# Six layers of local attention: another order of instructions on each engine

**Profile.** How to read it: one execution, slowest core, us unless ns; L and a number is a source line. 1 busy time by engine, 2 the same in 40 slices (tenths; PEclk the granted TensorE clock), 3 DMA queues, 4 the chain that set the end, 5 groups by cost and what they waited for, 6 DMA issues and landing times. The chain is left out here.

```text
span 901.2 us, 16857 instructions; the slowest of 8 cores (893.9 to 901.2 us)
## 1 busy us (share of the span) xinstructions
PE 738.1 (82%) x6229; PEld 506.2 (56%) x6229; DVE 672.9 (75%) x1360; ACT 545.0 (60%) x1270; POOL 426.1 (47%) x432
## 2 busy tenths in 40 slices
PE   6977888898888888897989898778885868698884
PEld 4834565566546745664566466546674656144462
DVE  3649986997799589959886898236699647889545
ACT  3226866687677677667766687346762537156632
POOL 1716764674476367726762675040997081700000
PEclk9899999999999999999999999879895887599996
DMA  8211100320131014101500110020201001100000
GB/s 242 90 32 42 43 2 23 96 90 1 43 124 42 2 42 134 34 1 42 166 2 1 41 43 2 14 81 0 77 1 42 6 4 52 39 4 2 1 1 12
DMA packets 18594, 38.67 MB, mean 43 GB/s; under 512 B 6216, under 2 KB 12360, under 8 KB 16464
## 3 DMA queue, kind: packets, MB, share of 16 engines
q1 hardware_dynamic: 18512, 37.59, 14.5%
HBM read 24.21 MB, written 0.26 MB: 27 GB/s over the span
## 5 line engine op out<-in xcount | busy, mean ns | idle before, releaser
L1018 POOL TENSOR_TENSOR wb_work<-wb_work,wb_tab 128x256 f32<-128x256 f32 x192 | 171.4, 913 | 112.9 <-DVE wb_work L945 112.4
L761 PE MATMUL bank<-wb_w_qkv,wb_ysh 128*128 128x512 f32 x192 | 105.9, 641 | 1.5 <-DVE wb_work L945 1.0
L1029 POOL TENSOR_TENSOR wb_pr<-wb_pr,wb_den 128x512 f32<-128x512 f32 x48 | 55.9, 1164 | 85.9 <-DVE wb_den L974 85.9
L767 PE MATMUL bank<-ident,wb_work 128*128 128x128 f32 x384 | 60.7, 282 | 23.5 <-POOL wb_work L1023 13.5
L945 DVE TENSOR_TENSOR wb_work<-bank,wb_rn 128x512 f32<-128x512 f32 x96 | 65.8, 685 | 16.5 <-ACT wb_rn L863 16.5
L937 DVE TENSOR_REDUCE wb_ss<-wb_work 128x8 f32<-128x512 f32 x96 | 65.0, 677 | 17.6 <-ACT wb_work L857 17.6
L952 DVE TENSOR_TENSOR wb_work<-wb_work,wb_tab 128x512 f32<-128x512 f32 x96 | 73.1, 761 | 1.7 <-issue 0.2
L767 PEld LDWEIGHTS bank<-ident,wb_work 128*128 128x128 f32 x384 | 42.8, 141 | 52.2 <-POOL wb_work L1023 24.9
L857 ACT ACTIVATE wb_work<-bank 128x512 f32<-128x512 f32 x96 | 56.5, 590 | 24.2 <-PE bank L761 23.3
L1023 POOL TENSOR_TENSOR wb_work<-wb_work 128x512 f32<-128x512 f32 x48 | 64.1, 1335 | 9.8 <-DVE wb_work L952 3.8
L780 PE MATMUL bank<-wb_w_qkv,wb_ysh 128*128 128x512 f32 x96 | 55.0, 657 | 15.5 <-DVE wb_ysh L999 9.6
(11 more groups left out here) (478 smaller groups left out, 1854.8 us busy)
## 6 DMA issues: line engine op xcount, KB each, us to landing
wb_w_qkv<-in_L_ffn_Wqkv SPq DMA_DIRECT2D x6, 1536.0 KB, 9.6
wb_vs<-wb_v SPq DMA_DIRECT2D x12, 768.0 KB, 5.2
wb_w_o<-in_wb_wo SPq DMA_DIRECT2D x6, 512.0 KB, 10.1
wb_w<-in_L_ffn_W SPq DMA_DIRECT2D x6, 341.0 KB, 10.3
wb_vs<-wb_v SPq DMA_DIRECT2D x12, 128.0 KB, 5.3
wb_w<-in_wb_w SPq DMA_DIRECT2D x6, 192.0 KB, 10.1
sk_operands<-sk_PQ SPq DMA_DIRECT2D x2, 512.0 KB, 5.3
wb_scales<-in_wb_scales SPq DMA_DIRECT2D x6, 128.0 KB, 3.9
```

The lines of the kernel that those rows point to most:

```text
L761: e.matmul(self.B[n % 2][:, :], self.ysh[:, 128 * t:128 * t + 128], w.w_qkv[:, l % 2, f:f + 512], start=True, stop=True).then_inc(self.qk. ...
L767: m = e.transpose(self.B[2][:, 128 * y:128 * y + 128], self.ra[:, n % 2, 2 * y:2 * y + 2, :].rearrange("p a b -> p (a b)"), g.ident[:, :])
L1018: a = e.tensor_tensor(rb[:, :, o:o + 32], hat[:, :, s:s + 32], tab[:, l % 2, 2 * j + 1, t:t + 1, o:o + 32].to_broadcast([128, 8, 32]), ALU ...
```

**Old kernel.**

| what | us |
|---|---|
| time, median of 2 runs | 902.44 |
| profiled execution, its own time | 902.97 |
| its span, slowest core (core 0) | 901.2 |
| spans of the 8 cores | 893.9 to 901.2 |
| TensorE busy | 738.1 (82%) |
| VectorE busy | 672.9 (75%) |
| ScalarE busy | 545.0 (60%) |
| GpSimd busy | 426.1 (47%) |

**Computes.**

```python
def rot(x, s): return x * cos * s + rotate_half(x) * sin * s
def attn_layer(x, Wqkv, qs, ksc, Wo):
    q, k, v = jnp.split(x @ Wqkv, 3, -1)          # 16 heads of 64
    q, k = l2norm(q) * qs, l2norm(k) * ksc
    q, k = rot(q, scale), rot(k, 1.0 / scale)
    out = local_attention(q, k, v)                # window 32 and the one before it
    return out @ Wo
def ffn_layer(x, g, bln, W1, b1, W2, b2):
    mu = x.mean(-1, keepdims=True)
    var = ((x - mu) ** 2).mean(-1, keepdims=True)
    xn = (x - mu) / jnp.sqrt(var + 1e-05) * g + bln
    a, gate = jnp.split(xn @ W1 + b1, 2, -1)
    return a * jax.nn.gelu(gate, approximate=False) @ W2 + b2
for i in range(6):
    x = attn_layer(shift_tokens(x), ...) + x
    x = ffn_layer(shift_tokens(x), ...) + x
```

**Change tried.** Only the table of beats is changed. No instruction, size, buffer or wait is added or taken away; the places of instructions in the queues change. By these numbers, the sum of squares of the next part stands ahead of the cosine product of this one on VectorE (before, behind it); the second turn, on TensorE, of the layer norm's variance stands earlier; and the inverse deviation of stream 1's layer norm stands ahead of the first turned copy of stream 0's next layer on ScalarE.

```diff
@@ WINDOW_BEATS
-    "period": 56.6, "lag": 19.1, "part": 2.62, "qk": 4.18, "square": 0.47, "ss": 1.67, "rnorm": 2.31, "hat": 3.3,
-    "cos": 3.93, "sin": 4.35, "rot": 5.33, "turn": 6.67, "turned": 6.92, "values": -0.04, "next_values": 2.67, "v_copy": 1.25, "unit0": 11.59,
-    "unit1": 14.97, "unit2": 21.35, "unit3": 26.33, "max": 1.52, "exp": 3.11, "sum": 4.24, "norm": 4.77, "p_turn": 6.4, "p_copy": 7.06,
-    "av": 8.89, "o_copy": 9.64, "out0": 33.35, "out1": 37.67, "ffn": 40.41, "centre": 0.45, "y1": -7.16, "ln_square": 1.38, "var": 4.63,
-    "rstd": 4.86, "ln_norm": 6.53, "up": 7.3, "gelu": 8.26, "gated": 9.29, "down": 10.11, "y2": 14.65, "table": -19.49, "move": 12.21,
+    "period": 56.96, "lag": 19.05, "part": 2.65, "qk": 3.68, "square": 0.74, "ss": 1.9, "rnorm": 2.32, "hat": 3.57, "cos": 5.17,
+    "sin": 6.34, "rot": 5.87, "turn": 6.27, "turned": 7.44, "values": 0.23, "next_values": 2.38, "v_copy": 2.33, "unit0": 10.93,
+    "unit1": 15.2, "unit2": 21.25, "unit3": 26.39, "max": 1.92, "exp": 2.89, "sum": 3.24, "norm": 6.26, "p_turn": 6.2, "p_copy": 7.22,
+    "av": 8.69, "o_copy": 10.69, "out0": 33.01, "out1": 38.03, "ffn": 39.93, "centre": 0.58, "y1": -33.58, "ln_square": 1.61, "var": 2.67,
+    "rstd": 5.16, "ln_norm": 6.05, "up": 8.11, "gelu": 9.86, "gated": 9.53, "down": 9.8, "y2": 14.63, "table": -16.77, "move": 15.95,
```

**Estimate beforehand.** Chains across engines, with VectorE in front of a wait, were taken to set the pace. Gains of 12 and 3 us gave 902 - 15 = 887 us, rounded up to 889 us for new waits; range 868 to 908 us.

**Outcome.** Change in run time: -3.3%.

The kernel takes 873.49 us, the median of 9 runs, against 902.95 us before (8 runs): a ratio of 0.9671, with a 95% interval of 0.9657 to 0.9685, or 29.5 us less. In some executions the cores of one die run at a lower granted clock (0.82 against 0.94 in one of the kernel after); the medians are over all executions, while every ratio and, in the table of the experiments, every gain leaves those slow ones out, by which this gain is 29.3 us. In the profiled executions the cores' spans went from 893.9–901.2 us to 866.6–871.6 us.

A forecast was written before the change was run, and what follows sets the result against it.

The forecast's parts named there:

- What bounds the stage: Six layers: no engine is full and none free; chains across engines, with VectorE in front of a wait, set the pace.
- The cosine term: Layer beginnings, VectorE: sum of squares ahead of cosine product saves about 0.6 us per even part, 29 at most; 12 taken.
- The layer norm term: Layer norm's variance and inverse deviation, earlier in two queues: half a microsecond per layer, 3 us more.
- Nothing is removed otherwise: most other beats move without changing neighbours.: All other moved beats: no further gain counted; the forecast is only rounded up a little for new waits in order.
- The way to the slower side: VectorE stops for unready squares and exponentials: 0.25 us for each of 96 parts, 24 us, 926 us; over 2% slower 0.08.

**Why the prediction had the right sign and half the size.**

**The main cause.** The kernel became 29.5 us faster chiefly because VectorE takes the next part's sum of squares and its clamp ahead of this part's cosine product. With that alone moved, the kernel gained 11.9 us, more than any other part tried on the old order; with that alone taken out of the finished change, it took 916.15 us, slower than before, and even its cores that kept a granted clock of 0.925 or more spanned 906.6 us at the longest, 35 us more than the longest of the finished kernel. But the cosine move is not the whole. The layer norm and the end of the feed-forward, with the norm's square moved as the change moves it, gave 5.8 us more beside it, and everything else of the change 11.6 us more.

**What bounds the stage: right in kind.** The prediction said that no engine is full and that chains between the engines set the pace. A layer went from 85.4 to 80.5 us with the same instructions.

**The cosine term: right by its total, not by its parts; that is luck.** The prediction counted 0.6 us for 48 even parts, let the odd parts keep their 3.40 us from one normalisation product (hat) to the next, took a good third to a half, and came to 12 us; alone, the move gave 11.9 us. The parts went otherwise. At the beginning of a layer, with the cosine products alone moved, it was 2.03 instead of 3.22 us behind the even part, a saving twice as large as the one counted, and 4.67 instead of 3.40 us behind the odd one, since VectorE then stood 1.37 us in front of its rotary sum for GpSimd's sine products. The prediction had read such a wait already in the kernel before; there the rotary sum followed the clamp at once, and it was the clamp that took 0.67 us. It took the wait for the inverse norm from the idle time of one row, 16.5 us. The larger wait was not in idle time. The clamp of the sum of squares, 128x8, takes 0.17 us by itself and took 0.54 us on the mean; the 35.9 us above its shortest were counted as busy. All 71 long ones ended when a GpSimd instruction ended. In the old order hat, cosine product, sum of squares and clamp followed one another while GpSimd, released by the hat, ran its sine products; the clamp came in the middle of them, and the inverse norm behind it waited. In the new order the clamp comes sooner, and the two sine products, without the cosine product beside them, took 1.41 instead of 1.92 us. The time above the clamp's shortest was 24.6 us with the cosine products alone moved and 9.4 us in the finished change, and VectorE's total busy time fell by 30.7 us. This is read from the traces; no run took the sine products away from GpSimd, so its share of the 29.5 us by itself isn't measured.

**The layer norm term: too small.** The prediction gave it 3 us. Beside the cosine products it measured 5.8 us. That it is a gain at all hangs on a detail that the prediction didn't name: the variance product may only stand early in TensorE's queue if its square stands early in ScalarE's. Without that one exchange the same places turned 17.7 us of gain into 0.7 us, as TensorE stood 1.69 us for the square, its granted clock was 0.57 of full speed over the next 4 us, and stream 0's inverse deviation came 2.9 us later.

**The step that failed: "Nothing is removed otherwise: most other beats move without changing neighbours."** This term was put at nothing and measured 11.6 us: that is what the finished change gains (29.3 us) beyond the kernel with only the cosine products, the layer norm with its square and the end of the feed-forward moved (17.7 us). The reason given for it was wrong as well. By the two tables of beats, 82 pairs of pieces change their order in a layer, and 53 of these hold no cosine product; the softmax's sum, for one, went ahead of the next sum of squares and cosine product, and its exponential ahead of a square and of an inverse norm. So 12, 3 and 0 us were forecast, and 11.9, 5.8 and 11.6 us measured, each on top of the ones before it. What the 11.6 us are made of stays open. With the cosine products less far back in the finished change 3.7 us were lost, with overlapping intervals. The softmax's sum, exponential and copy gave 3.0 us beside the cosine products, and 20.9 us were lost with them put behind again in the finished change; but both kernels also changed the order of pairs that the change leaves alone (in the second, an exponential stood behind a copy of 1.2 us), and so neither number is the worth of the softmax's places. The projections and the copies of the values and of the attention's output, which change places too, were not tried.

**The terms don't add.** The cosine products are worth 11.9 us in the old order and 35 us or more in the new one. A sum of terms, each read from the old trace, can't show this.

**The way to the slower side didn't come.** It held that the sum of squares and the softmax sum, both earlier, would stop VectorE for squares and exponentials, for 24 us. The wait for squares did grow, from 17.6 to 26.3 us, and that for exponentials from 9.1 to 9.8 us, 9 us together, and the kernel became faster all the same. A kernel with the feed-forward's places alone did become slower, 929.12 us, by another way: VectorE stood in front of the layer norm for 15.7 us, with the next hats behind it, and TensorE for about 2 us in each layer in front of the variance product, whose square had been left behind.

**What to carry to other kernels.**

Where several engines share chains, read the mean of each small instruction against its shortest: an instruction of 0.17 us with a mean of 0.54 us hides a wait that no idle column shows, and here it was twice the wait that did show (35.9 against 16.5 us). Change orders as a set: an instruction moved ahead in one engine's queue needs its producer moved ahead in the other's, or everything behind it waits; one such pair was worth 17 us. Don't add up the worth of moves measured or read one at a time; try them taken out of the finished order as well. And when you put a part back by numbers like these beats, compare the whole order that comes out with the orders before and after: one kernel here lost 20.9 us with five pairs in an order that neither had.

**What the runs showed of the hardware that wasn't expected.**

- A 128x8 tensor_scalar on VectorE took 0.17 us with GpSimd idle and up to 1.21 us with it at work; all 71 that took over 0.25 us ended within 0.08 us of the end of a GpSimd instruction. The 128x512 hat, which reads PSUM and a 128x8 tile, took 0.68 us whether GpSimd worked or not.
- GpSimd's 128x256 product took mostly 0.72 us. Two in a row took 1.41 us at the beginning of a layer after, and 1.92 us before, where VectorE's cosine product ran beside the first of them. In the kernel before, 72 of 192 took 1.16 us or more, all of them beside a cosine product.
- TensorE fell to a mean granted clock of 0.57 in the 4 us after a stretch in which it had been busy for 1.72 of 4.5 us with its two longest waits 1.10 and 1.69 us; the variance product then took 1.20 instead of 0.60 us, as at the lower of its two levels, 1.2 GHz instead of 2.4 GHz. With the cosine products put back in the finished order, cores that kept 0.925 or more spanned 899.2 to 906.6 us and one at 0.865 spanned 913.8 us.
